# Group norm and attention on eight cores: first image's normalisation by halves, fp32 group sums, fourteen warm-ups, a first high part on two engines, another order in the last output

## The chip, the cores and the metric

The kernel runs on the 8 cores of one Trainium2 chip. Each core takes two of the sixteen images and works by itself; there is no exchange between cores. A core has TensorE (matmuls, PE in the profile), VectorE (DVE), ScalarE (ACT), GpSimd (POOL) and SyncE (SP), which issues every DMA here. The time is the device time in microseconds of the slowest of the eight cores.

## The reference

Per image, x has 512 channels and 1024 tokens:

```python
xg = x.reshape(b, G, c // G, n)              # G = 8 groups of 64 channels, n = 1024 tokens
mean = xg.mean(axis=(2, 3), keepdims=True); var = xg.var(axis=(2, 3), keepdims=True)
xn = ((xg - mean) * rsqrt(var + EPS)).reshape(b, c, n) * gamma[:, None] + beta[:, None]
q, k, v = (einsum('oc,bcn->bon', w, xn) + bias[:, None] for w, bias in ((wq, bq), (wk, bk), (wv, bv)))
attn = softmax(einsum('bci,bcj->bij', q, k) * c ** -0.5, axis=-1)
out = einsum('bcj,bij->bci', v, attn)
return x + einsum('oc,bcn->bon', wp, out) + bp[:, None]
```

## The kernel before

Every large product is done as three f32r products: each operand is kept as a high part (rounded to f32r, names `..._hi`) and a low part (the rest, `..._lo`), and hi x hi, hi x lo and lo x hi are added in PSUM. ScalarE mostly makes the high part by a copy, and VectorE the low part by a subtraction (the helper `low`, L493).

The work of a core, in the order of TensorE:

1. **Warm-ups** (L287): nine matmuls of ones, of no use to the result.
2. **m** = wk^T wq, 48 matmuls of 128 x 128 by 128 x 512 (L272), from `qk_in`, which comes by DMA in four row tiles k. ScalarE makes tile k's high part as one copy of 1024 columns (L392; the first 512 are wk, the others wq), VectorE its low part. For k = 0, 1, 2 TensorE makes four hi x hi matmuls as soon as the high part is there and eight others behind the low part; the last tile's twelve wait for its low part and finish the four banks in turn.
3. **n** = wv^T wp^T in the same way, 48 matmuls from `vp_in`, with the two group sums of the first image set between them (L266). The low part of tile 1 is made by GpSimd (L225).
4. For each image: **y** = m xn (L325), the **scores** y^T xn (L354), **z** = xn^T n (L365), and **v**, the output z^T attn (L379), with the softmax on VectorE and ScalarE in between. Each is cut into tiles of 128 x 512, one bank each, in a ring of six banks. In the first image the first four y tiles are done together, k outermost, so that they can begin with xn's first channel tile.

**The norm of the first image.** x arrives in four tiles of 128 channels. VectorE takes mean and variance of each channel (L518, L520), splits the four means into `sum_hi` and `sum_lo` (`split_sum`, L523 and L493), and TensorE multiplies both with `group_mean`, a 128 x 128 matrix that averages over 64 channels (`group_sum(0, 0)`). VectorE takes the group mean from PSUM, makes deviation and square (L533 to L538), splits again, and a second group sum gives the variance; GpSimd raises it to -1/2 (L229); VectorE makes scale and shift (L550 to L554). Then xn is made tile by tile over all 1024 tokens: tiles 0 and 2 normalised by VectorE (L557), 1 and 3 by ScalarE (L406), high parts by ScalarE (L410), low parts by VectorE. What VectorE does in between in program order is m_lo(2), m_lo(3), vp_lo(2) and vp_lo(3). For the second image the same sums run in the shade of the first image's attention; its two group sums stand behind the first two output tiles of TensorE.

**The last output.** A tile of the output is taken from PSUM with a multiplication by the reciprocal row sums (L737), then bias and x are added (L741), and SP stores it. The last of the sixteen tiles goes in two pieces of 256 columns: scale, add, scale, add.

Each engine runs its own program in the order in which it is written; semaphores are the only ties between them.

Of the kernel before, what the change touches and what calls it, by code (L numbers as in the profile page):

```python
# [8 lines left out]
def groupnorm_attention(nc, x, w_qk, w_vp, wq_t, wk_t, wp, vectors, bias_rows, out):  # L9
# [6 lines left out]
    P = 128  # L16
# [22 lines left out]
    WARM_UPS = 9  # L39
# [12 lines left out]
    with ctx:  # L52
# [15 lines left out]
        group_mean = sb("group_mean", [P, P], f32r)  # L68
        sum_hi, sum_lo = sb("sum_hi", [P, CT], f32r), sb("sum_lo", [P, CT], f32r)
# [47 lines left out]
        vectors_ready = sem("vectors_ready")  # L117
        qk_hi_ready, qk_lo_ready = sem("qk_hi_ready"), sem("qk_lo_ready")
# [14 lines left out]
        sum_hi_ready, sum_lo_ready = sem("sum_hi_ready"), sem("sum_lo_ready")  # L133
# [7 lines left out]
        DVE_NORMALISES = (0, 2)  # L141
# [90 lines left out]
        def _(pe):  # L232
# [55 lines left out]
            pe.wait_ge(mean_filled, P // GC)  # L288
            for k in range(CT - 1):
# [29 lines left out]
            def image(b, more):  # L319
# [69 lines left out]
        def _(act):  # L389
            for k in range(CT):  # L390
# [14 lines left out]
            def normalise(c):  # L405
                act.activation(x_in[:, c, :], x_in[:, c, :], ACT.Identity, bias=x_shift[:, c:c + 1],  # L406
                               scale=x_scale[:, c:c + 1]).then_inc(xn_by_act, 1)

            def split_xn(c):
                act.activation(xn_hi[:, c, :], x_in[:, c, :], ACT.Copy).then_inc(xn_hi_ready, 1)  # L410
# [13 lines left out]
            def image(b, more):  # L424
# [48 lines left out]
                if more:  # L473
                    act.wait_ge(norm_step, NORM_STEPS * (b + 2))
                    for c in range(CT):
                        normalise(c)
                        act.wait_ge(xn_by_act, 2 + CT * b + c + 1)
# [6 lines left out]
        def _(dve):  # L484
# [37 lines left out]
            def split_sum(n, values):  # L522
                dve.tensor_copy(sum_hi[:, :], values).then_inc(sum_hi_ready, 1)  # L523
                dve.wait_ge(sum_hi_ready, n)
                low(sum_lo[:, :], values, sum_hi[:, :]).then_inc(sum_lo_ready, 1)

            def channel_means_out(nb):
                dve.wait_ge(mean_ready, CT * (nb + 1))
                split_sum(2 * nb + 1, mean_var[:, :, 0])

            def group_mean_in(nb):
# [7 lines left out]
                dve.wait_ge(norm_step, NORM_STEPS * nb + 3)  # L539
                split_sum(2 * nb + 2, sqv[:, :])  # L540
# [15 lines left out]
            def normalise(c):  # L556
                dve.tensor_scalar(x_in[:, c, :], x_in[:, c, :], x_scale[:, c:c + 1], x_shift[:, c:c + 1],  # L557
                                  ALU.mult, ALU.add).then_inc(xn_by_dve, 1)

            def split_xn(nb, c):  # L560
                dve.wait_ge(xn_hi_ready, CT * nb + c + 1)
# [62 lines left out]
            dve.memset(group_mean[:, :].bitcast(f32), 0.0).then_inc(mean_zeroed, 1)  # L624
            dve.wait_ge(mean_zeroed, 1)
            for g in range(P // GC):
                rows = slice(g * GC, (g + 1) * GC)
                dve.memset(group_mean[rows, rows].bitcast(f32), 1.0 / GC).then_inc(mean_filled, 1)
# [9 lines left out]
            channel_means_out(0)  # L638
            m_in(2)
            group_mean_in(0)  # L640
            m_in(3)
            group_var_in(0)
# [3 lines left out]
            normalise(DVE_NORMALISES[0])  # L646
            vp_lo(3)
            split_xn(0, 0)
            normalise(DVE_NORMALISES[1])
            for c in range(1, CT):  # L650
                split_xn(0, c)
# [21 lines left out]
            def image(b, more):  # L673
# [57 lines left out]
                def output(n, cols=slice(0, H), drained=None):  # L731
                    w = VJ * b + n
                    outputs = w if drained is None else drained - 1
                    dve.wait_ge(v_filled, w + 1)
                    if outputs > 0:
                        dve.wait_ge(out_ready, outputs)
# [3 lines left out]
                    dve.wait_ge(v_drained, w + 1 if drained is None else drained)  # L740
                    dve.scalar_tensor_tensor(x_res[w % RES][:, cols], turned[:, cols], g_col[:, n % CT:n % CT + 1],  # L741
                                             x_res[w % RES][:, cols], ALU.add, ALU.add).then_inc(out_ready, 1)
# [33 lines left out]
                if more:  # L776
                    channel_means_out(b + 1)
# [39 lines left out]
                if not more:  # L817
                    for n, cols in enumerate(LAST_PIECES):
                        output(VJ - 1, cols, VJ * B + n)
# [35 lines left out]
```

## Time and profile before

| | |
|---|---|
| median of 3 timed runs | 322.01 us (321.68 to 322.82) |
| the profiled execution's own time | 302.57 us |
| its span, slowest core (core 3) | 300.8 us |
| spans of cores 0 to 7 | 298.9, 300.6, 299.1, 300.8, 298.9, 299.6, 300.0, 298.6 us |
| TensorE busy | 291.3 us, 97% of the span |
| VectorE, ScalarE, GpSimd busy | 215.0 (71%), 108.1 (36%), 5.6 us (2%) |
| mean granted TensorE clock | 0.996 to 1.000 of full speed on all cores |

The profile is of one execution and shows the slowest core unless another is named. It tells per engine when an instruction started, how long it took and what ended the idle time before it. The chain of waits goes back from the last instruction, at each step to what released it. Matmuls are pipelined: one of 512 columns is shown with 0.39 us, while the next starts 0.23 us later. The timed runs lie 19.4 us above the profiled execution's time.

### The profile page before, as it was taken

How to read it: one execution, taken by the hardware profiler on the slowest of the kernel's cores; microseconds unless marked ns; L12 is line 12 of the kernel's file. 1: busy time of each engine (PE TensorE's matmuls, PEld its weight loads, DVE VectorE, ACT ScalarE, POOL GpSimd, SP SyncE). 2: the span in 40 equal slices, each digit the busy share in tenths (PEclk: the TensorE clock that was granted, in tenths of full speed). 3: DMA queues.
4: the chain of work that ended last, by engine and by line, in shares of the span. 5: the costliest groups of instructions: out<-in, count | busy, mean ns of one | idle time of the engine just before them, and what ended most of it. 6: DMA issues, size and time to landing. Idle time of an engine off the chain costs nothing.

```text
span 300.8 us, 3351 instructions; the slowest of 8 cores (298.6 to 300.8 us)
## 1 busy us (share of the span) xinstructions
PE 291.3 (97%) x1265; PEld 238.8 (79%) x1265; DVE 215.0 (71%) x414; ACT 108.1 (36%) x159; POOL 5.6 (2%) x8
## 2 busy tenths in 40 slices
PE   6998899999999999999999999999999999999994
PEld 4885688888888888888888888888888888888882
DVE  2696889998689999997898422122899899962232
ACT  3542743122169454614700122222395357300000
POOL 0014000000000000001000000000000000000000
PEclk9999999999999999999999999999999999999999
DMA  6997224082000000005402510000000000034221
GB/s 172 311 342 224 98 77 139 2 271 77 0 2 1 1 2 0 0 0 139 142 1 84 162 35 0 0 2 0 0 0 2 0 1 3 0 115 142 94 70 70
DMA packets 9232, 20.93 MB, mean 70 GB/s; under 512 B 1024, under 2 KB 1280, under 8 KB 9216
## 3 DMA queue, kind: packets, MB, share of 16 engines
q1 hardware_dynamic: 9216, 20.72, 22.2%
q8 instruction: 10, 0.16, 0.2%
q14 instruction: 6, 0.05, 0.0%
HBM read 16.52 MB, written 4.19 MB: 69 GB/s over the span
## 4 chain that ended last, share of the span: by engine, by line
PE 93%; DVE 2%; DMA 2%; POOL 1%; ACT 1%; issue 0%; DVEq 0%; POOLq 0%
PE bank L379 29%; PE bank L354 29%; PE bank L365 14%; PE bank L325 14%; PE bank L272 6%; DMA score<-w_qk 2%; POOL at_lo L225 1%; POOL rstd L229 1%; DVE at_lo L493 0%; ACT at_hi L392 0%; DVE aux L741 0%; ACT at_hi L396 0%; DVE aux L737 0%; DVE x_in L557 0%; ACT m_hi L401 0%
## 5 line engine op out<-in xcount | busy, mean ns | idle before, releaser
L379 PE MATMUL bank<-at_hi,yz_hi 128*128 128x512 f32 x128 | 50.0, 390 | 0.0
L379 PE MATMUL bank<-at_lo,yz_hi 128*128 128x512 f32 x128 | 49.8, 389 | 0.0
L354 PE MATMUL bank<-xn_hi,yz_hi 128*128 128x512 f32 x128 | 49.8, 389 | 0.0
L354 PE MATMUL bank<-xn_lo,yz_hi 128*128 128x512 f32 x128 | 49.8, 389 | 0.0
L354 PE MATMUL bank<-xn_hi,yz_lo 128*128 128x512 f32 x128 | 49.8, 389 | 0.0
L379 PE MATMUL bank<-at_hi,yz_lo 128*128 128x512 f32 x128 | 49.8, 389 | 0.0
L433 ACT ACTIVATE score<-bank,r_col 128x512 f32<-128x512 f32 x32 | 21.7, 686 | 37.6 <-PE bank L354 25.4
L493 DVE TENSOR_TENSOR at_lo<-score,at_hi 128x512 fp32r<-128x512 f32 (+1 forms) x37 | 27.8, 755 | 7.4 <-ACT at_hi L392 7.4
L438 ACT ACTIVATE score<-score 128x512 f32<-128x512 f32 x32 | 20.1, 627 | 25.9 <-DVE score L712 25.9
L379 PEld LDWEIGHTS bank<-at_hi,yz_lo 128*128 128x128 f32 x128 | 24.0, 188 | 5.0
L354 PEld LDWEIGHTS bank<-xn_lo,yz_hi 128*128 128x128 f32 x128 | 24.0, 188 | 5.0
L354 PEld LDWEIGHTS bank<-xn_hi,yz_lo 128*128 128x128 f32 x128 | 24.0, 188 | 5.0
L379 PEld LDWEIGHTS bank<-at_lo,yz_hi 128*128 128x128 f32 x128 | 24.0, 188 | 5.0
L354 PEld LDWEIGHTS bank<-xn_hi,yz_hi 128*128 128x128 f32 x128 | 24.0, 188 | 4.9
L689 DVE TENSOR_TENSOR bank<-score,bank 128x512 f32<-128x512 f32 x24 | 16.6, 691 | 15.8 <-ACT score L433 15.3
L379 PEld LDWEIGHTS bank<-at_hi,yz_hi 128*128 128x128 f32 x128 | 24.0, 188 | 4.9
L451 ACT ACTIVATE yz_hi<-bank,u_col 128x512 fp32r<-128x512 f32 x16 | 10.7, 691 | 46.6 <-PE bank L325 42.5
L737 DVE TENSOR_TENSOR aux<-bank,aux 128x512 f32<-128x512 f32 (+1 forms) x17 | 11.2, 660 | 20.5 <-PE bank L379 19.9
L325 PE MATMUL bank<-xn_hi,m_hi 128*128 128x512 f32 x64 | 24.9, 389 | 0.0
L325 PE MATMUL bank<-xn_lo,m_hi 128*128 128x512 f32 x64 | 24.9, 389 | 0.0
L325 PE MATMUL bank<-xn_hi,m_lo 128*128 128x512 f32 x64 | 24.9, 389 | 0.0
L365 PE MATMUL bank<-n_hi,xn_hi 128*128 128x512 f32 x64 | 24.9, 389 | 0.0
(85 smaller groups left out, 419.2 us busy)
## 6 DMA issues: line engine op xcount, KB each, us to landing
x_in<-x SPq DMA_DIRECT2D x8, 512.0 KB, 9.7
aux<-x SPq DMA_DIRECT2D x16, 256.0 KB, 3.9
out<-aux SPq DMA_DIRECT2D x15, 256.0 KB, 2.6
score<-w_qk SPq DMA_DIRECT2D x4, 512.0 KB, 7.5
aux<-w_vp SPq DMA_DIRECT2D x3, 512.0 KB, 13.2
score<-wq_t SPq DMA_DIRECT2D x1, 1024.0 KB, 12.6
score<-wk_t SPq DMA_DIRECT2D x1, 1024.0 KB, 6.5
score<-wp SPq DMA_DIRECT2D x1, 1024.0 KB, 6.3
```

The costliest lines, as they stand in the source:

```text
L225: pool.tensor_tensor(parts_lo[:, VP + 1, :], vp_in[1], parts_hi[:, VP + 1, :].bitcast(f32), ALU.subtract).then_inc(vp_lo_by_pool, 1)
L272: return pe.matmul(banks[t][:, :], l[:, first + k, tile(t)], r[:, first + k, H:2 * H], start=(k == 0 and m == 0), stop=(k == CT - 1 and m ...
L325: last = pe.matmul(acc(job)[:, :], l, r, start=(k == 0 and n == 0), stop=(k == CT - 1 and n == 2))
L354: last = pe.matmul(acc(first + S0 + n)[:, :], l, r, start=(k == 0 and m == 0), stop=(k == CT - 1 and m == 2))
L365: last = pe.matmul(acc(first + Z0 + t)[:, :], l, r, start=(k == 0 and m == 0), stop=(k == CT - 1 and m == 2))
L379: last = pe.matmul(acc(first + V0 + n)[:, :], l, r, start=(k == 0 and m == 0), stop=(k == NT - 1 and m == 2))
L433: act.activation(score[:, n % NT, :], acc(first + S0 + n)[:, :], ACT.Identity, bias=r_col[:, n % NT:n % NT + 1]).then_inc(s_drained, 1)
L438: act.activation(score[:, t, :], score[:, t, :], ACT.Exp, scale=SCALE).then_inc(exp_ready, 1)
L451: act.activation(y_hi[:, c, half(h)], acc(first + n)[:, :], ACT.Identity, bias=u_col[:, c:c + 1]).then_inc(y_hi_ready, 1)
L493: return dve.tensor_tensor(lo, src, hi.bitcast(f32), ALU.subtract)
L689: dve.tensor_tensor(col_max[:, :], score[:, t, :], col_max[:, :], ALU.max).then_inc(max_taken, 1)
L737: dve.tensor_tensor(turned[:, cols], acc(first + V0 + n)[:, cols], row_sum[n // CT][:, cols], ALU.mult).then_inc(v_drained, 1)
```

## The change

Five things change, and nothing else:

- `WARM_UPS` goes from 9 to 14.
- The first high part of `qk_in` is made in two halves: ScalarE the first 512 columns, VectorE the other 512, with a semaphore of its own, which TensorE and VectorE wait for.
- `split_sum`, `sum_hi` and `sum_lo` go. `group_mean` is fp32, and a group sum is one fp32 product of it with the channel means, or with `sqv`. On VectorE m_lo(2) and m_lo(3) each move one step later. This holds for both images.
- xn of the first image is made by halves of 512 tokens, first of all four tiles, then the second halves of all four. VectorE now normalises tiles 1 and 3, ScalarE 0 and 2. The first four y tiles wait for the first halves alone; the fifth waits for the second halves.
- The last output tile does both scales, then both adds.

```diff
-    WARM_UPS = 9
+    WARM_UPS = 14
...
-        group_mean = sb("group_mean", [P, P], f32r)
-        sum_hi, sum_lo = sb("sum_hi", [P, CT], f32r), sb("sum_lo", [P, CT], f32r)
+        group_mean = sb("group_mean", [P, P])
...
-        DVE_NORMALISES = (0, 2)
+        DVE_NORMALISES = (1, 3)
+        FIRST_XN, ACT_FIRST = NH * CT, NH * (CT - len(DVE_NORMALISES))
...
             def group_sum(nb, n):
-                pe.wait_ge(sum_lo_ready, 2 * nb + n + 1)
+                if n == 0:
+                    pe.wait_ge(mean_ready, CT * (nb + 1))
+                else:
+                    pe.wait_ge(norm_step, NORM_STEPS * nb + 3)
...
-                for part in (sum_hi, sum_lo):
-                    last = pe.matmul(side[nb][:, 0:CT], group_mean[:, :], part[:, :],
-                                     start=(part is sum_hi), stop=(part is sum_lo))
-                last.then_inc(side_filled, 1)
+                values = mean_var[:, :, 0] if n == 0 else sqv[:, :]
+                pe.matmul(side[nb][:, 0:CT], group_mean[:, :], values, start=True, stop=True).then_inc(side_filled, 1)
...
             pe.wait_ge(mean_filled, P // GC)
+            pe.wait_ge(first_hi_by_dve, 1)
...
-                            pe.wait_ge(xn_lo_ready, CT * b + k + 1)
+                            pe.wait_ge(xn_lo_ready, FIRST_XN + CT * (b - 1) + k + 1)
+                        elif b == 0 and n == CT:
+                            pe.wait_ge(xn_lo_ready, CT + k + 1)
...
-            for k in range(CT):
+            act.wait_ge(qk_loaded[0], 16)
+            act.activation(parts_hi[:, QK, 0:H], qk_in[:, 0, 0:H], ACT.Copy).then_inc(qk_hi_ready, 1)
+            for k in range(1, CT):
                 act.wait_ge(qk_loaded[k], 16)
...
-            for c in range(CT):
-                if c in DVE_NORMALISES:
-                    act.wait_ge(xn_by_dve, DVE_NORMALISES.index(c) + 1)
-                else:
-                    normalise(c)
-                    act.wait_ge(xn_by_act, c // 2 + 1)
-                split_xn(c)
+            for h in range(NH):
+                for c in range(CT):
+                    if c in DVE_NORMALISES:
+                        act.wait_ge(xn_by_dve, len(DVE_NORMALISES) * h + DVE_NORMALISES.index(c) + 1)
+                    else:
+                        normalise(c, half(h))
+                        act.wait_ge(xn_by_act, CT // 2 * h + c // 2 + 1)
+                    split_xn(c, half(h))
...
+            dve.wait_ge(qk_loaded[0], 16)
+            dve.tensor_copy(parts_hi[:, QK, H:2 * H], qk_in[:, 0, H:2 * H]).then_inc(first_hi_by_dve, 1)
+            dve.wait_ge(first_hi_by_dve, 1)
...
+                def last_output(n):
+                    w = VJ * b + n
+                    dve.wait_ge(res_loaded[w % RES], 16 * (w // RES + 1))
+                    dve.wait_ge(out_ready, w)
+                    dve.wait_ge(v_filled, w + 1)
+                    for cols in LAST_PIECES:
+                        scaled(n, cols)
+                    for m, cols in enumerate(LAST_PIECES):
+                        dve.wait_ge(v_drained, w + 1 + m)
+                        added(n, cols)
```

VectorE's program between the first image's channel statistics and its first low part of xn, before (bank0 holds the group sums, `m_lo<-bank2` is m_lo(2), `at_lo<-aux` vp_lo(2), `at_lo<-score` vp_lo(3)):

```order
L493 TENSOR_TENSOR m_lo<-bank2,m_hi 128x512
L533 COPY mean_g<-bank0 128x4
L534 TENSOR_TENSOR dev<-mean_var,bank0 128x4
L536 TENSOR_TENSOR sq<-dev 128x4
L538 TENSOR_TENSOR sqv<-sq,mean_var 128x4
L523 CAST sum_hi<-sqv 128x4
L493 TENSOR_TENSOR sum_lo<-sqv,sum_hi 128x4
L493 TENSOR_TENSOR m_lo<-bank3,m_hi 128x512
L544 TENSOR_SCALAR var_g<-bank0 128x4
L493 TENSOR_TENSOR at_lo<-aux,at_hi 128x1024
L550 TENSOR_TENSOR x_scale<-rstd,vec 128x4
```

The same place on VectorE in the changed kernel, whose line numbers are other ones:

```order
L533 TENSOR_TENSOR dev<-mean_var,bank0 128x4
L535 TENSOR_TENSOR sq<-dev 128x4
L537 TENSOR_TENSOR sqv<-sq,mean_var 128x4
L501 TENSOR_TENSOR m_lo<-bank2,m_hi 128x512
L541 TENSOR_SCALAR var_g<-bank0 128x4
L501 TENSOR_TENSOR m_lo<-bank3,m_hi 128x512
L501 TENSOR_TENSOR at_lo<-aux,at_hi 128x1024
L547 TENSOR_TENSOR x_scale<-rstd,vec 128x4
```

The cast and the subtraction are gone, m_lo(2) has moved from ahead of the first group sum's result to behind `sqv`, and m_lo(3) from ahead of `var_g` to behind it.

Further on VectorE, from the first normalisation to the last low part of xn, in the changed kernel (`x_in<-x_in` is a normalisation, `xn_lo` a low part, `at_lo<-score` vp_lo(3); before, all were of 1024 columns, and there were half as many):

```order
L554 TENSOR_SCALAR x_in<-x_in,x_scale,x_shift 128x512
L501 TENSOR_TENSOR at_lo<-score,at_hi 128x1024
L501 TENSOR_TENSOR xn_lo<-x_in,xn_hi 128x512
L554 TENSOR_SCALAR x_in<-x_in,x_scale,x_shift 128x512
L501 TENSOR_TENSOR xn_lo<-x_in,xn_hi 128x512 x3
L554 TENSOR_SCALAR x_in<-x_in,x_scale,x_shift 128x512 x2
L501 TENSOR_TENSOR xn_lo<-x_in,xn_hi 128x512 x4
```

vp_lo(3) has one normalisation of 512 columns ahead of it where one of 1024 stood, and two more normalisations and four more low parts stand ahead of n_lo.

## Rows read from the trace of the kernel before

**Rows 1.** The chain that ended last, shares of the span by engine.

```profile
PE 93%; DVE 2%; DMA 2%; POOL 1%; ACT 1%; issue 0%; DVEq 0%; POOLq 0%
```

**Rows 2.** Core 3's chain in order of time: start us, us, what.

```profile
5.69 1.07 ACT at_hi L392
...
6.89 12.94 PE bank L272 x48
...
21.55 2.40 POOL at_lo L225
...
26.10 0.13 PE bank L266 x2
...
26.91 0.18 DVE sum_hi L523
...
27.28 0.60 DVE m_lo L493
...
28.02 1.93 POOL rstd L229
...
30.65 0.81 DVE x_in L557
31.46 1.15 DVE at_lo L493
...
34.75 21.76 PE bank L325 x96
```

**Rows 3.** Timeline of core 3's TensorE: start us, us, engine, line, operation, count, idle.

```profile
1.46 4.21 PE L287 MATMUL bank<-xn_lo 128*128 128x512 f32 x9 [1.46 <-DVE xn_lo L623]
6.89 2.05 PE L272 MATMUL bank<-at_hi 128*128 128x512 f32 x4 [1.23 <-ACT at_hi L392]
8.73 1.91 PE L272 MATMUL bank<-at_hi,at_lo 128*128 128x512 f32 x4
10.44 1.19 PE L272 MATMUL bank<-at_lo,at_hi 128*128 128x512 f32 x4
```

**Rows 4.** Timeline of core 7's TensorE at the same place.

```profile
5.32 1.16 PE L272 MATMUL bank<-at_hi 128*128 128x512 f32 x4
```

**Rows 5.** Costliest groups: line, engine, operation, shapes, count, busy us, mean ns, idle.

```profile
L438 ACT ACTIVATE score<-score 128x512 f32<-128x512 f32 x32 | 20.1, 627 | 25.9 <-DVE score L712 25.9
```

**Rows 6.** Timeline of core 3's VectorE: last low part of qk_in, last channel statistics.

```profile
13.02 1.23 DVE L493 TENSOR_TENSOR at_lo<-score,at_hi 128x1024 fp32r<-128x1024 f32 x1 [0.70 <-ACT at_hi L392]
...
23.13 0.21 DVE L520 BATCH_NORM_AGGREGATE mean_var<-stats 128x2 f32<-128x12 f32 x1
```

**Rows 7.** Chains of core 6 (first two rows) and core 7 (last).

```profile
5.07 14.37 DMA aux<-w_vp
...
33.90 21.77 PE bank L325 x96
...
4.83 13.32 DMA aux<-w_vp
```

**Rows 8.** Timeline of core 3's TensorE (PEld: weight loads) at the second group sum.

```profile
27.33 0.19 PEld L266 LDWEIGHTS bank<-sum_hi,group_mean 128*128 128x128 f32 x1 [0.51 <-DVE sum_lo L493]
...
27.44 0.19 PEld L266 LDWEIGHTS bank<-sum_lo,group_mean 128*128 128x128 f32 x1
27.46 0.25 PE L266 MATMUL bank<-sum_lo,group_mean 128*128 128x4 f32 x1
```

**Rows 9.** Timeline of core 3's VectorE in the score stage: y_lo(5) to y_lo(7).

```profile
60.38 2.06 DVE L679 SCALAR_TENSOR_TENSOR yz_lo<-bank,u_col,yz_hi 128x512 fp32r<-128x512 f32 x3
```

**Rows 10.** Timeline of core 3's VectorE at the end.

```profile
296.40 0.42 DVE L737 TENSOR_TENSOR aux<-bank,aux 128x256 f32<-128x256 f32 x1 [3.90 <-PE bank L379]
296.93 0.48 DVE L741 SCALAR_TENSOR_TENSOR aux<-aux,g_col 128x256 f32<-128x256 f32 x1
297.52 0.42 DVE L737 TENSOR_TENSOR aux<-bank,aux 128x256 f32<-128x256 f32 x1
298.05 0.48 DVE L741 SCALAR_TENSOR_TENSOR aux<-aux,g_col 128x256 f32<-128x256 f32 x1
```

More of the change, by code:

```diff
@@ L554, in scale_shift, with normalise, split_first_xn @@
                 dve.tensor_tensor(x_shift[:, :], beta, ms[:, :], ALU.subtract).then_inc(norm_step, 1)
-            def normalise(c):
-                dve.tensor_scalar(x_in[:, c, :], x_in[:, c, :], x_scale[:, c:c + 1], x_shift[:, c:c + 1],
+            def normalise(c, h):
+                dve.tensor_scalar(x_in[:, c, half(h)], x_in[:, c, half(h)], x_scale[:, c:c + 1], x_shift[:, c:c + 1],
                                   ALU.mult, ALU.add).then_inc(xn_by_dve, 1)
+            def split_first_xn(c, h):
+                dve.wait_ge(xn_hi_ready, CT * h + c + 1)
+                low(xn_lo[:, c, half(h)], x_in[:, c, half(h)], xn_hi[:, c, half(h)]).then_inc(xn_lo_ready, 1)
             def split_xn(nb, c):
-                dve.wait_ge(xn_hi_ready, CT * nb + c + 1)
+                dve.wait_ge(xn_hi_ready, FIRST_XN + CT * (nb - 1) + c + 1)
                 low(xn_lo[:, c, :], x_in[:, c, :], xn_hi[:, c, :]).then_inc(xn_lo_ready, 1)
@@ L627, in _ @@
                 rows = slice(g * GC, (g + 1) * GC)
-                dve.memset(group_mean[rows, rows].bitcast(f32), 1.0 / GC).then_inc(mean_filled, 1)
+                dve.memset(group_mean[rows, rows], 1.0 / GC).then_inc(mean_filled, 1)
+            dve.wait_ge(qk_loaded[0], 16)
+            dve.tensor_copy(parts_hi[:, QK, H:2 * H], qk_in[:, 0, H:2 * H]).then_inc(first_hi_by_dve, 1)
+            dve.wait_ge(first_hi_by_dve, 1)
             for k in range(CT):
@@ L637, in _ @@
             channel_stats(0, 3)
-            channel_means_out(0)
+            dve.wait_ge(mean_ready, CT)
+            group_mean_in(0)
             m_in(2)
-            group_mean_in(0)
+            group_var_in(0)
             m_in(3)
-            group_var_in(0)
             vp_lo(2)
@@ L645, in _ @@
             dve.wait_ge(norm_step, NORM_STEPS)
-            normalise(DVE_NORMALISES[0])
+            normalise(1, 0)
             vp_lo(3)
-            split_xn(0, 0)
-            normalise(DVE_NORMALISES[1])
+            split_first_xn(0, 0)
+            normalise(3, 0)
             for c in range(1, CT):
-                split_xn(0, c)
+                split_first_xn(c, 0)
+            normalise(1, 1)
+            normalise(3, 1)
+            for c in range(CT):
+                split_first_xn(c, 1)
             for t in range(CT):
@@ L729, in z_in, with scaled, added, output @@
                     low(z_lo[:, t, :], acc(first + Z0 + t)[:, :], z_hi[:, t, :]).then_inc(z_drained, 1)
[L731 to L736, printed above, removed]
+                def scaled(n, cols=slice(0, H)):
                     dve.tensor_tensor(turned[:, cols], acc(first + V0 + n)[:, cols], row_sum[n // CT][:, cols],
                                       ALU.mult).then_inc(v_drained, 1)
-                    dve.wait_ge(res_loaded[w % RES], 16 * (w // RES + 1))
-                    dve.wait_ge(v_drained, w + 1 if drained is None else drained)
-                    dve.scalar_tensor_tensor(x_res[w % RES][:, cols], turned[:, cols], g_col[:, n % CT:n % CT + 1],
-                                             x_res[w % RES][:, cols], ALU.add, ALU.add).then_inc(out_ready, 1)
+                def added(n, cols=slice(0, H)):
+                    res = x_res[(VJ * b + n) % RES][:, cols]
+                    dve.scalar_tensor_tensor(res, turned[:, cols], g_col[:, n % CT:n % CT + 1], res,
+                                             ALU.add, ALU.add).then_inc(out_ready, 1)
+                def output(n):
+                    w = VJ * b + n
+                    dve.wait_ge(v_filled, w + 1)
+                    if w > 0:
+                        dve.wait_ge(out_ready, w)
+                    scaled(n)
+                    dve.wait_ge(res_loaded[w % RES], 16 * (w // RES + 1))
+                    dve.wait_ge(v_drained, w + 1)
+                    added(n)
+                def last_output(n):
+                    w = VJ * b + n
+                    dve.wait_ge(res_loaded[w % RES], 16 * (w // RES + 1))
+                    dve.wait_ge(out_ready, w)
+                    dve.wait_ge(v_filled, w + 1)
+                    for cols in LAST_PIECES:
[3 more added lines that the diff above has]
+                        added(n, cols)
                 for n in range(CT):
@@ L817, in image @@
                 if not more:
-                    for n, cols in enumerate(LAST_PIECES):
-                        output(VJ - 1, cols, VJ * B + n)
+                    last_output(VJ - 1)
             for b in range(B):
```

25 lines of the change are left out of this document (7 added, 18 removed).

## Prediction

> **What bounds the kernel now.** I read the chain of waits by engine first [rows 1]: TensorE holds 93% of the span, so the middle of the kernel can't be shortened by moving work on the other engines; only what stands ahead of TensorE's unbroken stretch, and behind it, can go. The chain in order of time on the slowest core, 3 [rows 2], says where the stretch begins: the first matmuls of the y stage start at 34.75 us and from there TensorE goes on without a wait to 296.4. On every core the part behind that start takes the same time (300.8 - 34.75 = 266.05 on core 3, 300.0 - 33.90 = 266.1 on core 6), so **a core's span is set by when its y stage starts**, plus the tail.
>
> Ahead of 34.75 the chain reads: the 48 matmuls of the m product from 6.89 to 19.83, ScalarE's m_hi and vp_hi(1), GpSimd's subtraction (21.55 to 23.95), eight matmuls, the group sum at 26.10, VectorE's small steps, GpSimd's power (1.93 us), the scale and shift, the normalisation of 1024 columns (0.81), vp_lo(3), the last eight matmuls. From the end of m to the group sum are 26.10 - 19.83 = 6.27 us, from there to y 8.65.
>
> The third view is TensorE by itself at the start [rows 3]. Nine warm-ups on core 3 are followed by an idle gap of 1.23 us (the wait for the first at_hi), and the next four matmuls take 1.84 us to the start of the following four, 0.46 each: that is the 1.2 GHz level. Only at 10.44 does a four take 1.19, its last one's tail included, against 2.05 at 6.89: that is 2.4 GHz. On core 7 [rows 4] the first real matmul follows the warm-ups at 5.32 with no gap, and its four take 1.16: already the fast level. The late cores are the slow ones: the reported time is that of the core whose TensorE got fast last.
>
> **The change part by part.**
>
> *Longer warm-up and the first high part on two engines.* A slow warm-up costs (5.32 - 1.46)/9 = 0.43 us [rows 3, 4], a fast one 0.23. Five more behind the nine (which hand over at about 5.3) end between 6.4 and 7.6. ScalarE's first at_hi, from 5.69, takes 1.07 for 1024 columns [rows 2]; 512 columns of an activation from SBUF take 0.63 [rows 5], so the half is there 0.44 earlier, at 6.3 instead of 6.75. VectorE's half is a copy of 512 columns: at most 0.69, a third of what three two-input operations of that length take [rows 9], at least half of it; either way it ends by 6.4 and VectorE was idle there. So data come before the warm-ups end, the gap of 1.23 us is gone, and real work starts at 7.3 (taken between 6.4 and 7.6, near the slow end since core 3 was slow all that time) instead of 6.89: 0.4 later, but fast. The 48 matmuls at 21.76/96 = 0.227 [rows 2] take 10.9: m ends at 18.2 instead of 19.83, a gain of 1.65. The lo parts keep up: the last of the four, at 13.02 + 1.23 = 14.25 [rows 6], is wanted only for the last 12 matmuls, from 15.5. If the clock rises later than the end of the warm-ups, the gain shrinks by half of the delay.
>
> What is late next: the group sum needs mean_ready, at 23.34 [rows 6], and GpSimd's product, which waits for the landing of the second half-weight w_vp. On core 3 the new group sum would come at 18.2 + 6.27 = 24.5, behind both. On core 6 the chain starts at that very DMA: it lands at 5.07 + 14.37 = 19.44, against 18.15 on core 7 [rows 7]. There m is already done and the clock gives nothing. So core 3's y would come forward, but **core 6, with y at 33.90, is the next slowest**, and gains only what lies behind the group sum.
>
> *Group sums as one fp32 product.* Two casts and subtractions go; on the chain the second pair is 27.28 - 26.91 = 0.37 [rows 2]. The first pair stands ahead of m_lo(2) in the shade of GpSimd. m_lo(2) now covers the wait for the second sum as m_lo(3) did, and m_lo(3) with vp_lo(2) (0.6 + 1.2) lie under the power's 1.93: no cost, with 0.1 to 0.4 us to spare. vp_lo(2) comes some 0.3 later against the group sum, which TensorE doesn't feel, as it waits for vp_lo(3) behind it anyway. I count 0.3. Against it, the price of the fp32 product: no row shows one. A pair of f32r products adds 0.13 on the chain [rows 2] and its two weight loads start 0.11 apart [rows 8]; so one fp32 product lies between one pass (0.1 less) and two further passes (0.22 more). I take 0.1 more for each: one on the chain at the start (the second is covered), two in TensorE's unbroken stretch between the images, 0.3 in all; bounds -0.3 to +0.7.
>
> The Trainium skill (FP8 and Floating Point Precision, TensorE Precision Notes) speaks against this edit: it has true FP32 as four passes through the array. By that the product would be at the upper end, and the sum 0.4 us worse.
>
> *xn by halves.* Ahead of vp_lo(3) VectorE now normalises 512 columns instead of 1024: 0.81 [rows 2] becomes 0.41 (in proportion) to 0.69 (a two-input operation of 512 columns, as above); I take 0.5, a gain of 0.3. The rest is covered: TensorE needs xn_lo(0) only after eight matmuls (1.8 us at 0.227) behind vp_lo(3), and xn's first tile by halves (0.5 + 0.6 on ScalarE, 0.6 on VectorE) is there before. Per k chunk TensorE takes 12 x 0.227 = 2.72 us, VectorE and ScalarE at most 1.3 each for a half tile (0.7 and 0.6). The second halves are wanted 10.9 us later. The six more VectorE operations put n_lo and y_lo at most 0.6 us later; the first bound to feel it is the fourth score tile, which TensorE reaches at 34.75 + 21.76 + 3 x 2.72 = 64.7, while y_lo(5) is done by 61.1 [rows 9]: 3.6 us of cover, so even with TensorE 2 us ahead nothing waits. SP's loads behind vp_lo and GpSimd's two steps keep their order.
>
> *The last output.* Today scale, add, scale, add, each behind a semaphore: starts 296.40, 296.93, 297.52, 298.05, end 298.53 [rows 10]; three gaps of 0.11 each. Two scales and two adds wait for nothing fresh: 0.33 gained at least. Operations in a row also overlap: three of 0.74 take 2.06 [rows 9], 0.08 saved at each of three joints, 0.57 at most. The first store goes out a little later, but well ahead of the second. I take 0.45.
>
> **The sum.** Slowest y start 34.75 -> core 6's 33.90 - 0.3 (casts) - 0.3 (half normalisation) + 0.1 = 33.4, a gain of 1.35; two fp32 sums later +0.2; the tail -0.45. Together 1.6 us: the profiled execution's 302.57 would become 301.0. The median of the timed runs is 322.01, 19.4 above that; I take the difference as constant, so **320.4**.
>
> **The rivals.**
> *A: the loads land evenly.* If the latest landing of the second w_vp is like core 7's 18.15 to 18.7, all cores follow the 24.5 of core 3: y at 34.75 - 1.65 - 0.6 + 0.1 = 32.6, gain 2.15 + 0.25 = 2.4: **319.6**. For it: seven cores of the trace are not held by it past that; against: with eight cores one late landing is enough.
> *B: the warm-ups only stand in the way.* If on some core the clock rises at 10.4 as today, real work starts at 7.5, 0.6 later, and 7 slow matmuls follow: m ends at 19.8, gain nothing; with 0.5 behind the group sum and 0.25 from the rest: **321.2**. For it: nine warm-ups (4.2 us) were not enough on core 3; against: there the engine had idled for 1.23 us, and that gap is closed.
> *C: the fp32 product is slow (slower side).* If its four passes don't overlap, each is a weight load of 0.19 and a product of 0.25 [rows 8] in a row, 1.75 us against 0.23 now, 1.5 more each: 2.7 at the start (0.3 of the second is covered), 3.0 between the images, so 1.9 won without the product turns into 3.8 lost: **325.8**. It decides from 0.55 us more per product. Against it: f32r's loads overlap today [rows 8].
> *D: the first halves don't help y*, because TensorE still waits for vp_lo(3) and the group sum is later than I think: only the tail and some 0.3 remain: **321.3**.
>
> **How the numbers follow.** A run of this kernel tells a change of 0.3% (0.97 us) from none. Forecast 0.48, A 0.25, B 0.12, D 0.08, C 0.05, and 0.02 for something unseen. Faster are the forecast and A, and about a fifth of B and D: 0.77; same the rest of B and D: 0.16; slower C and the unseen: 0.07. The range takes in A with the tail's upper bound and a cheap fp32 product (319.1) and B and D (321.5).
>
> **What would show it.** Right: no idle gap between the warm-ups and the first at_hi matmul on any core, 0.23 us a matmul from 8.5 us at the latest, m ending near 18.2 on core 3, a slowest y start between 32.6 and 33.4 held by w_vp's landing, 0.1 to 0.3 us for a group sum, about 1.7 instead of 2.13 us for the last four VectorE operations. Wrong: slow matmuls beyond 9 us, a group sum of over 0.5 us, TensorE waiting in the y or score stage, or a difference between the profiled and the timed runs that is not constant.

## The result, and the profile after

The changed kernel took **321.1 us** (median of 10 runs, 320.69 to 321.42); the kernel before, in the same comparison, 321.5 us (median of 10, 302.74 to 322.83). By executions at the highest clock that each of them reached, the ratio is **1.0606 (95% 1.0587 to 1.0625)**: two executions of before took 302.8 us and none of the changed kernel did. To read these numbers and everything below: in most executions on record each pair of cores (0 and 1, 2 and 3, 4 and 5, 6 and 7) runs either at the full granted clock or with one stretch of some 160 us at a granted clock of 0.81 (mean near 0.90, "low"), a low pair takes about 20 us longer, and the slowest core is the time. In the first comparison 39 of the changed kernel's 40 pairs were low, and 8 of before's 10 executions had the low time.

The profile of the changed kernel is of such an execution. Busy time by stretch on core 0, in the columns stretch, length, PE, PEld, DVE, ACT, POOL, granted clock, DMA share, GB/s:

```profile
0.00:12.00 12.00, 10.54 (x34) 8.50 (x35) 3.73 (x7) 3.73 (x4) 0.30 (x5) 1.00 0.80 218
20.00:160.00 140.00, 139.06 (x533) 115.14 (x532) 111.08 (x229) 61.15 (x91) 4.41 (x3) 0.81 0.22 66
180.00:310.00 130.00, 130.00 (x575) 107.64 (x574) 73.03 (x134) 39.56 (x64) 0.00 (x0) 1.00 0.14 38
```

The clock falls at 13 to 14 us and comes back at about 175 under the same load. The profile of before had 0.996 to 1.000 throughout. So the two pages of the profile can't be subtracted; the chain of core 0, the slowest core, shows why:

```profile
5.42 14.57 DMA aux<-w_vp
...
21.22 2.40 POOL at_lo L226
...
26.05 0.15 PE bank L270 x2
...
27.71 0.60 DVE m_lo L501
28.31 1.14 DVE at_lo L501
...
29.50 4.58 PE bank L274 x16
34.07 25.21 PE bank L328 x96
...
184.50 21.76 PE bank L328 x96
```

The 96 matmuls of y take 25.21 us where those of the second image, at the full clock, take the 21.76 of [rows 2]. TensorE's start is as forecast: against [rows 3] the idle gap is gone, on every core, and the first products are at 2.4 GHz (core 3; 1.09 us for four, where 2.05 stood):

```profile
1.46 5.26 PE L289 MATMUL bank<-xn_lo 128*128 128x512 f32 x14 [1.46 <-DVE xn_lo L624]
6.55 1.09 PE L274 MATMUL bank<-at_hi 128*128 128x512 f32 x4
```

**At the full clock the changed kernel is the faster one.** Three further sets of runs (1, 2 and 4 below), each on a chip of its own, had executions of it with no low pair: 300.17, 300.37 and 300.93 us, against 302.78, 302.58 and 302.80 for before in the same sets, so 1.9 to 2.6 us less (ratio in set 2 0.9925, 95% 0.9905 to 0.9945; in set 4 0.9946, 0.9925 to 0.9968). With one low pair: 320.16 against 323.12 in set 1 and 320.45 against 322.80 in set 2. The chain of its core 3 at the full clock (set 2) answers to [rows 2]:

```profile
24.40 0.13 PE bank L270 x2
...
28.15 0.55 DVE x_in L554
28.70 1.15 DVE at_lo L501
...
31.99 21.76 PE bank L328 x96
...
124.47 0.12 PE bank L270 x2
```

From the group sum to y are 31.99 - 24.40 = 7.59 us (7.57 to 7.68 on the cores whose chain shows the first sum), against 8.65 before. The product in the middle takes 0.12 us, as the pair did on core 3 before:

```profile
127.23 0.12 PE bank L266 x2
```

### The profile page after: what moved, and what is told of

Its sections match the earlier page's. It is cut to its first block, busy times and chain, and to the rows that moved or that the text cites. A ratio compares the mean times of both kernels' runs of the same rounds, so it can differ in the third digit from the quotient of the medians.

```text
span 319.1 us, 3365 instructions; the slowest of 8 cores (317.4 to 319.1 us)
## 1 busy us (share of the span) xinstructions
PE 312.7 (98%) x1270; PEld 258.4 (81%) x1270; DVE 214.9 (67%) x413; ACT 109.3 (34%) x165; POOL 4.7 (1%) x8
## 2 busy tenths in 40 slices
DMA packets 9232, 20.93 MB, mean 66 GB/s; under 512 B 1024, under 2 KB 1280, under 8 KB 9216
## 4 chain that ended last, share of the span: by engine, by line
PE 90%; DMA 5%; SPq 1%; DVE 1%; POOL 1%; ACT 0%; issue 0%; DVEq 0%; POOLq 0%
PE bank L359 29%; PE bank L384 29%; PE bank L370 15%; PE bank L328 15%; DMA aux<-w_vp 5%; PE bank L274 2%; POOL at_lo L226 1%; SPq L155 1%; DVE m_lo L501 0%; SPq L161 0%; DVE at_lo L501 0%; ACT at_hi L403 0%; SPq L158 0%; DVE aux L740 0%; PE bank L270 0%
## 5 line engine op out<-in xcount | busy, mean ns | idle before, releaser
L359 PE MATMUL bank<-xn_hi,yz_hi 128*128 128x512 f32 x128 | 52.6, 411 | 0.0
L359 PE MATMUL bank<-xn_hi,yz_lo 128*128 128x512 f32 x128 | 52.6, 411 | 0.0
L359 PE MATMUL bank<-xn_lo,yz_hi 128*128 128x512 f32 x128 | 52.6, 411 | 0.0
L384 PE MATMUL bank<-at_hi,yz_hi 128*128 128x512 f32 x128 | 52.3, 409 | 0.0
L384 PE MATMUL bank<-at_lo,yz_hi 128*128 128x512 f32 x128 | 52.1, 407 | 0.0
L384 PE MATMUL bank<-at_hi,yz_lo 128*128 128x512 f32 x128 | 52.0, 407 | 0.0
L359 PEld LDWEIGHTS bank<-xn_hi,yz_lo 128*128 128x128 f32 x128 | 26.0, 203 | 5.3
L359 PEld LDWEIGHTS bank<-xn_lo,yz_hi 128*128 128x128 f32 x128 | 26.0, 203 | 5.3
L370 PE MATMUL bank<-n_hi,xn_lo 128*128 128x512 f32 x64 | 26.3, 411 | 0.0
L370 PE MATMUL bank<-n_lo,xn_hi 128*128 128x512 f32 x64 | 26.3, 411 | 0.0
```

What stands on the lines that cost most here:

```text
L359: last = pe.matmul(acc(first + S0 + n)[:, :], l, r, start=(k == 0 and m == 0), stop=(k == CT - 1 and m == 2))
L370: last = pe.matmul(acc(first + Z0 + t)[:, :], l, r, start=(k == 0 and m == 0), stop=(k == CT - 1 and m == 2))
L384: last = pe.matmul(acc(first + V0 + n)[:, :], l, r, start=(k == 0 and m == 0), stop=(k == NT - 1 and m == 2))
```

## The experiments

Five sets, each on one chip with the kernel before beside it (set 3 stands further down); medians of the executions with no low pair, the medians of all where there is none, and the count of low pairs:

| set | kernel | us, full clock (executions) | low pairs |
|---|---|---|---|
| 1 | before, 9 warm-ups | 302.78 (3) | 23 of 76 |
| 1 | before, 14 | none; 323.55 (6) | 19 of 24 |
| 1 | changed, 14 | 300.17 (2) | 5 of 28 |
| 1 | changed, 9 | 300.89 (6) | 0 of 24 |
| 2 | before, 9 | 302.58 (8) | 8 of 56 |
| 2 | changed, 5 | 301.74 (8) | 0 of 32 |
| 2 | changed, 9 | 300.74 (5) | 3 of 28 |
| 2 | changed, 14 | 300.37 (3) | 4 of 24 |
| 2 | changed, 20 | 301.36 (6) | 1 of 28 |
| 4 | before, 9 | 302.80 (5) | 7 of 44 |
| 4 | changed, 14 | 300.93 (6) | 0 of 24 |
| 4 | vp_lo(2) ahead of m_lo(3) | 301.33 (5) | 2 of 24 |
| 4 | split sums, new order | 300.98 (6) | 0 of 24 |
| 4 | vp_lo(3) ahead of xn | 300.57 (5) | 1 of 24 |
| 5 | before, 9 | 302.74 (4) | 12 of 44 |
| 5 | before, 14 | none; 323.47 (10) | 30 of 40 |
| 5 | vp_lo(3) ahead of xn | 300.07 (3) | 4 of 28 |

Four executions in sets 2 and 4, of 343 to 345 us, had two low pairs each, one of them at a mean of 0.82, so low for nearly all of the span; they count as two low pairs.

### The level of the clock, and the warm-ups

Both kernels again, and each with the other's number of warm-ups:

```diff
-    WARM_UPS = 14
+    WARM_UPS = 9        # 5 and 20 too; in the kernel before: 9 to 14
```

> The changed kernel once more, beside the kernel before on the same chip. Executions come at two levels of mean granted TensorE clock, about 0.90 (some 321 us) and about 1.00 (some 302 us). Theory 1, the level has nothing to do with the change: the changed kernel shows both levels here, and at the same level it is 0.5 to 2.4 us faster: about 300.5 at 1.00 against 302.7, about 321.0 at 0.90 against 321.9. Theory 2, the change itself brings the lower level on (longer and denser work at the start on all cores): it never comes above 0.91, every run lies at 320.5 to 321.5, and the kernel before is at 302.7 in some.

> The kernel before against itself, for its profile and for how far two equal kernels differ. If its profile is at a mean granted clock of about 0.90, it should show the same shape as that of the changed kernel: a clock of 0.81 from about 14 us for some 160 us, then 1.00. Both theories expect 321.9 at 0.90 and 302.7 at 1.00, and a difference of no more than 0.3 us at the same level.

> The changed kernel with 9 warm-ups instead of 14. Theory 1 (the level is not the change's): both levels possible, and at the same level 1.0 to 1.7 us slower than with 14, as the late cores wait idle behind the warm-ups and run their first matmuls at 1.2 GHz. Theory 2 in its first form (the longer warm-up brings the lower clock on): this kernel is at 1.00 in some of its runs, near 302.

> The kernel before with 14 warm-ups and nothing else. Theory 1: both levels possible, at the same level 0.9 to 1.5 us faster than the kernel before: the idle gap between warm-ups and the first real matmul is closed, and the m product ends near 18.2 instead of 19.8 on the late cores. Theory 2 in its first form: never above 0.91. If the warm-ups only stand in the way (rival B), no faster than before by over 0.3 us.

Set 1 settles the sign: at either level the changed kernel is the faster one, by 2.6 and 3.0 us. Nine warm-ups in place of fourteen cost the changed kernel 0.7 us here and 0.4 in set 2, less than the 1.0 to 1.7 expected. The level looked like the warm-ups' doing: 9 to 14 took before from 1.2 low pairs an execution to 3.2. A second chip was to confirm it by dose:

> The changed kernel with 5 warm-up matmuls instead of 14, nothing else touched. The earlier runs show that pairs of cores run at a granted clock of about 1.0 or of about 0.9 (a long stretch at 0.81), and that a pair at 0.9 makes the run some 20 us longer. Theory (the longer warm-up raises the chance of that stretch): none or next to none of the 24 or so pairs low, and all times at the full clock; the first real matmuls then run at the lower level, so m ends later and the time is 301 to 302 us (9 warm-ups gave 300.9). Rival (the level is chance, or goes with the chip and the hour): the same share of low pairs as in the other three runs of this job. Rival on the start (the clock before the first product is of no account): 300.2, as with 14.

> The changed kernel with 9 warm-ups again, which had 0 of 24 pairs low and 300.9 us. Theory (the warm-up's length sets the chance): again no or one pair low, 300.6 to 301.3. Rival (chance, or chip and hour): a share of low pairs like that of the runs with 14 and 20 in this job, so some times near 320.5.

> The changed kernel as it is, 14 warm-ups, a third time: 39 of 40 pairs were low in the first comparison, 5 of 28 in the second. Theory: more low pairs than with 5 and 9 warm-ups, fewer than with 20; runs with no low pair at 300.1 to 300.3, the others at 319.9 to 321.4. Rival (chance, or chip and hour): the same share as the other three.

> The changed kernel with 20 warm-ups, six more, which end some 1.3 us later at 2.4 GHz and so after the first high part is ready on most cores. Theory: half or more of the pairs low, and nearly every time near 320 to 322; a run with all pairs at the full clock 300.3 to 301, since the first product starts later but the landing of w_vp, not m, bounds the slowest core. Rival (chance, or chip and hour): the same share of low pairs as with 5, 9 and 14.

The dose shows no trend: 20 warm-ups gave 1 low pair of 28, 9 gave 3. So for the changed kernel that theory fell, and I repeated the edit in the kernel before:

> The kernel before with 14 warm-ups instead of 9, a second time; in its first job 19 of its 24 pairs of cores stood at the low level against 23 of 76 for the kernel before with 9 on the same chip, while on another chip 5 to 20 warm-ups in the changed kernel made no difference (0 of 32, 3 of 28, 4 of 24, 1 of 28). Theory (the longer warm-up raises the share of low pairs): clearly more low pairs than the kernel before in this job, over half if that has a quarter. Rival (the level goes with the chip and the execution, not with the kernel): about the same share as the kernel before in this job. At the full clock both expect 301.4 to 302.2, 0.6 to 1.2 us less than before, by the earlier m.

It held there again, 1.1 low pairs an execution with 9 warm-ups and 3.0 with 14. In sets 1 and 5 together none of the 16 executions with 14 had under two low pairs, and 22 of the 30 with 9 had at most one. So what 14 warm-ups give the kernel before at the full clock could not be seen. At the low level they gave nothing: 323.55 and 323.47 us, against 323.21 and 323.14 for its low executions with 9, though more pairs were low. Cores 0, 4 and 6 of the profile with 14 in set 5 (span, mean clock):

```profile
core 0: 321.3 us, clock 0.906
...
core 4: 300.2 us, clock 0.999
...
core 6: 319.6 us, clock 0.904
```

and the stretches 14:34 and 40:160 of core 0 and then of core 6:

```profile
14.00:34.00 20.00, 17.59 (x76) 13.33 (x75) 16.73 (x36) 10.18 (x12) 4.32 (x2) 1.00 0.71 244
40.00:160.00 120.00, 120.00 (x461) 100.03 (x460) 94.56 (x199) 48.44 (x72) 1.01 (x1) 0.81 0.17 44
```

```profile
14.00:34.00 20.00, 18.67 (x70) 14.37 (x70) 16.71 (x35) 8.95 (x11) 4.32 (x2) 0.81 0.71 229
40.00:160.00 120.00, 120.00 (x461) 100.04 (x460) 95.52 (x200) 48.38 (x72) 1.01 (x1) 0.81 0.16 43
```

The stretch begins at 11 to 14 us or some 2 us into y, near 36, and lasts some 160 us either way. The early one costs less (319.6 against 321.3 us), since TensorE waits for other things in the start: it is busy for 17.59 of the 20 us from 14 to 34 at the full clock and for 18.67 at 0.81.

At the full clock the dose does show what a warm-up is worth. Core 3 with 5 warm-ups:

```profile
1.46 2.50 PE L289 MATMUL bank<-xn_lo 128*128 128x512 f32 x5 [1.46 <-DVE xn_lo L624]
7.12 2.05 PE L274 MATMUL bank<-at_hi 128*128 128x512 f32 x4 [3.16 <-ACT at_hi L396]
8.96 1.91 PE L274 MATMUL bank<-at_hi,at_lo 128*128 128x512 f32 x4
```

Behind 3.16 us of idleness the products start at 1.2 GHz; the 48 take 13.51 us, against some 10.9 with 14 or 20 warm-ups. Fourteen is the best of the four: with 20 the first product comes at 8.3 us on core 0, where its two operands were there by 6.0, and 1.0 us is given back.

### Undoing one part

Set 3 landed on a chip where cores 4 to 7 fell to 0.81 together, again and again, for 10 to 20 us at a time, in every execution but one (before 313.94 us). Its four kernels had no unchanged base beside them, so the traces carry the verdicts.

```diff
-                    for cols in LAST_PIECES:
-                        scaled(n, cols)
                     for m, cols in enumerate(LAST_PIECES):
+                        if m > 0:
+                            dve.wait_ge(out_ready, w + m)
+                        scaled(n, cols)
                         dve.wait_ge(v_drained, w + 1 + m)
                         added(n, cols)
```

> The changed kernel with the tail of before: scale, add, scale, add on the halves of the last output, all else as changed. All cores at the full clock give 300.2 to 300.5 for the changed kernel, so by that. Theory (the tail is a chain on the slowest core and nothing covers it): the traces show 2.13 us from the last product to the last add before and 1.54 after, so 0.5 to 0.6 more, 300.8 to 301.0. Rival (the store that follows the last add sets the end, and starts no earlier): 300.2 to 300.5.

It took 311.72 us. VectorE's last operations on core 3 of this run, and then of the changed kernel (set 2):

```profile
296.11 0.42 DVE L740 TENSOR_TENSOR aux<-bank,aux 128x256 f32<-128x256 f32 x1 [3.99 <-PE bank L384]
...
297.56 0.48 DVE L745 SCALAR_TENSOR_TENSOR aux<-aux,g_col 128x256 f32<-128x256 f32 x1
```

```profile
293.74 0.76 DVE L740 TENSOR_TENSOR aux<-bank,aux 128x256 f32<-128x256 f32 x2 [3.99 <-PE bank L384]
294.41 0.87 DVE L745 SCALAR_TENSOR_TENSOR aux<-aux,g_col 128x256 f32<-128x256 f32 x2
```

1.93 against 1.54 us from first start to last end: the order alone is worth 0.39; the other 0.20 against the 2.13 of [rows 10] come from the gaps between them, 0.11 us each there and 0.03 to 0.04 here. From the last end to the span's end it is 2.26 here and 2.42 there, so part of it is given back behind the store's issue.

xn by whole tiles again (`DVE_NORMALISES = (0, 2)`, the code of before):

> The changed kernel with the first image's xn by whole tiles again (VectorE normalises tiles 0 and 2 whole, the splits are of 1024 columns). Theory (the low part of w_vp's last chunk, which VectorE makes right behind its first normalisation, is PE's last wait before y): the whole normalisation takes 0.81 us where the half takes 0.55, so y starts some 0.3 us later on every core and the run at the full clock is 300.5 to 300.8. Rival (xn itself is the last wait, as the change seems to assume): a whole normalisation, cast and low part take about 2.7 us where the halves take 1.8 us, so 0.6 to 0.9 more, 300.9 to 301.3. Rival (w_vp's chunks cover all): 300.2 to 300.5.

311.83 us, without one execution of 598.6 us at the full clock that I can't explain. The first theory held: VectorE's normalisation ahead of vp_lo(3) took 0.81 us where the half takes 0.55, vp_lo(3) remained PE's last wait, and the stretch to y became 7.9 to 8.0 us, against 7.6 to 7.7 in the kernel just above, whose start is the changed one's.

```diff
-            dve.wait_ge(mean_ready, CT)
-            group_mean_in(0)
+            channel_means_out(0)
             m_in(2)
-            group_var_in(0)
+            group_mean_in(0)
             m_in(3)
+            group_var_in(0)
```

(with the two f32r parts and two products of before):

> The changed kernel with the group sums as before: VectorE splits them into two fp32r parts and PE adds two products. Theory (the fp32 product takes as long as the two fp32r ones, 0.13 us on the chain at the start, so the edit's worth is VectorE's two short operations): the first pair is covered by PE's pass over w_vp's second chunk, the second pair of 0.18 and 0.16 us with its gaps lies on the path, so 0.3 to 0.5 more, 300.5 to 301.0. Rival (the fp32 product costs 0.1 us more each, as the prediction took it, and four of them are on the path): 0.0 to 0.1 less or more, 300.2 to 300.5. Rival (PE's wait for w_vp's low parts covers the sums altogether): 300.2 to 300.5 as well, with y's start unmoved in the chain.

312.22 us, the longest of the set, and 8.41 to 8.45 us from the group sum to y: 0.75 more, double what the two operations cost. The trace shows the rest: GpSimd's power (`rstd`) takes 1.92 us here and 1.01 in the changed kernel. The last part undone:

```diff
-            act.activation(parts_hi[:, QK, 0:H], qk_in[:, 0, 0:H], ACT.Copy).then_inc(qk_hi_ready, 1)
-            for k in range(1, CT):
+            for k in range(CT):
...
-            dve.wait_ge(qk_loaded[0], 16)
-            dve.tensor_copy(parts_hi[:, QK, H:2 * H], qk_in[:, 0, H:2 * H]).then_inc(first_hi_by_dve, 1)
-            dve.wait_ge(first_hi_by_dve, 1)
```

> The changed kernel with the first high part of w_qk made by ScalarE alone. ScalarE's half takes 0.64 us and the whole about 1.05. Theory (the slowest cores are set by w_vp's landing or by the end of the warm-ups, not by the first high part): 0.0 to 0.2 more, 300.2 to 300.6, with the first product of real data later only on the cores on which the low part behind the high part is the first wait. Rival (the first high part is on the path of the slowest core): 0.4 more, 300.6 to 300.9.

311.63 us. PE had to wait for the whole high part on two cores (0.33 and 0.69 us), on six the warm-ups still ended last. Where data come early the part is off the path; the run can't price it.

### What the power waits for

The same 128 x 4 power, on core 3 of the kernel before and then of the changed kernel (set 2), with what VectorE did beside it:

```profile
27.79 0.15 DVE L544 TENSOR_SCALAR var_g<-bank 128x4 f32<-128x4 f32 x1
27.86 1.21 DVE L493 TENSOR_TENSOR at_lo<-aux,at_hi 128x1024 fp32r<-128x1024 f32 x1
28.02 1.92 POOL L229 TENSOR_TENSOR rstd<-var_g,half_neg 128x4 f32<-128x4 f32 x1 [4.09 <-DVE var_g L544]
...
30.06 0.16 DVE L550 TENSOR_TENSOR x_scale<-rstd,vec 128x4 f32<-128x4 f32 x1 [0.98 <-POOL rstd L229]
```

```profile
25.77 0.15 DVE L541 TENSOR_SCALAR var_g<-bank 128x4 f32<-128x4 f32 x1
25.84 0.68 DVE L501 TENSOR_TENSOR m_lo<-bank,m_hi 128x512 fp32r<-128x512 f32 x1
26.00 1.01 POOL L230 TENSOR_TENSOR rstd<-var_g,half_neg 128x4 f32<-128x4 f32 x1 [3.79 <-DVE var_g L541]
26.43 1.22 DVE L501 TENSOR_TENSOR at_lo<-aux,at_hi 128x1024 fp32r<-128x1024 f32 x1
27.57 0.15 DVE L547 TENSOR_TENSOR x_scale<-rstd,vec 128x4 f32<-128x4 f32 x1
```

Before, the power ended 0.87 us behind the end of vp_lo(2), whose two inputs lie in SBUF. Now it starts beside m_lo(3), which reads one input from PSUM. It ends only 0.49 us behind m_lo(3), so it did not wait for that operation's end and then run for 0.87 us, although the two operations differ in length too; and vp_lo(2), which now begins 0.43 us into it, doesn't lengthen it. By these rows what counts is what VectorE has under way when the power starts. The trace of before held the sign: the power of the second image, which starts beside an operation with one input in PSUM, takes 1.01 us on every core (core 3):

```profile
137.13 0.69 DVE L737 TENSOR_TENSOR aux<-bank,aux 128x512 f32<-128x512 f32 x1
137.18 1.01 POOL L229 TENSOR_TENSOR rstd<-var_g,half_neg 128x4 f32<-128x4 f32 x1 [107.23 <-DVE var_g L544]
```

In the changed kernel VectorE's scale (L547) waits no longer for the power, which ends at 27.01, but for VectorE's own two low parts ahead of it. Two edits of the changed kernel test this, first the exchange alone, then the split sums with the new order kept, beside their base:

```diff
-            m_in(3)
             vp_lo(2)
+            m_in(3)
             scale_shift(0)
```

> The changed kernel as it is, on the chip on which the next three run, as their base. From the first group sum to the start of y every core took 7.6 us in its traces at the full clock and 8.65 in those of before. Expected of both theories: 7.6 us again, some 2.2 to 2.6 us under before at the same level of the clock; the share of low cores is left open.

> The changed kernel with two operations of VectorE exchanged: the low part of w_vp's third chunk (both inputs in SBUF, 1.22 us) ahead of the low part of m's last tile (one input in PSUM, 0.68 us), so that the first of them runs beside GpSimd's power, as in the kernel before. Theory (the power waits for a VectorE operation that has both inputs in SBUF): GpSimd's power takes 1.9 us instead of 1.0, VectorE's scale starts 0.4 to 0.5 us later, and from the group sum to y are 8.0 us instead of 7.6; the run is 0.3 to 0.5 us longer. Rival (the power took 1.9 us before for another reason, for instance what stood ahead of it): 1.0 us, and 7.6 us or less to y, no longer run.

> The changed kernel with the split group sums of before, but with VectorE's operations in the order of the changed kernel, so that the low part of m's last tile still stands beside GpSimd's power. With the order of before as well the stretch from the group sum to y was 8.4 us. Theory (that edit's gain is two things: the split's own two operations and the power's partner): the power takes 1.0 us and the stretch 7.9 to 8.0 us, 0.37 more than the changed kernel's 7.6; the run 0.3 to 0.4 us longer. Rival (it is the split alone): 8.4 us, 0.8 us longer.

The exchange brought the power back to 1.92 us on every core (core 0):

```profile
26.65 1.21 DVE L501 TENSOR_TENSOR at_lo<-aux,at_hi 128x1024 fp32r<-128x1024 f32 x1
26.81 1.92 POOL L230 TENSOR_TENSOR rstd<-var_g,half_neg 128x4 f32<-128x4 f32 x1 [3.88 <-DVE var_g L541]
```

with 8.07 to 8.19 us to y on the cores held by the first sum. The run's median is 0.40 us longer, but the two sets of times overlap (300.76 to 301.38 us, the base 300.67 to 302.16), so the traces carry this verdict too. The split in the new order kept the power at 1.01; its stretch was 7.92 to 7.95 on such cores, 0.34 more, which the run (0.05) hardly shows: in the base's profile w_vp, landing at 20.16 us on core 4, held up the slowest core. So the stretch's 1.05 us are three things: the second pair of split operations, 0.37; the half normalisation, 0.81 - 0.55 = 0.26; and the power's partner, the rest, 0.4 to 0.5.

The Trainium skill (SBUF — State Buffer, Who interferes with whom) says that a VectorE instruction with two SBUF inputs contends with a GpSimd instruction that reads SBUF, and that one with at most one SBUF input, outside the two-port modes, does not. The trace agrees: 1.92 and 1.01 us.

### A version with an earlier y

vp_lo(3) is PE's last wait before y, and the chain shows VectorE's normalisation ahead of it:

```diff
-            normalise(1, 0)
             vp_lo(3)
+            normalise(1, 0)
```

> The changed kernel with VectorE's low part of w_vp's last chunk ahead of its first normalisation instead of behind it. Theory (PE's last wait before y is that low part, and xn has time to spare): it comes 0.5 us earlier, PE goes through its last sixteen matmuls with hardly a wait, y starts 0.4 to 0.6 us earlier (7.0 to 7.2 us behind the group sum), and the run is 0.4 to 0.6 us shorter, near 299.8 at the full clock. Rival (xn is as late as that low part): y then waits for xn's first low part, 7.5 us, and no gain.

> The changed kernel with the low part of w_vp's last chunk ahead of VectorE's first normalisation, on another chip. In its first job it was 0.36 us under the changed kernel and 2.2 us under before, at the full clock. Theory (PE's last wait before y): from the group sum to y 7.25 us on most cores again, and 2.3 to 3.0 us under before at the same level of the clock. Rival (the 0.36 us was the landing of w_vp in that job): 2.0 to 2.6 us under before, as the changed kernel was in its own jobs.

Core 3 (set 4), from the second group sum to y:

```profile
25.55 0.13 PE bank L270 x2
...
26.46 1.14 DVE at_lo L501
...
27.65 3.96 PE bank L274 x16
31.61 21.76 PE bank L328 x96
```

The last 16 matmuls go through nearly unbroken (16 x 0.227 = 3.63), now behind vp_lo(2). From the first sum to y are 7.23 to 7.40 us, where 7.0 to 7.2 were expected. The run's median is 0.36 us under the changed kernel beside it, just short of the 0.4 to 0.6 expected, and the two sets of times overlap slightly (300.36 to 300.86 us against 300.67 to 302.16). In set 5 it took 300.07 us, 2.67 under before; the changed kernel wasn't run there.

## Why the prediction was wrong

**The step that failed** is "I take the difference as constant". The 19.4 us between the profiled 302.57 and the timed 322.01 were no overhead: a run's time lies 1.8 us above its longest span at either level (302.57 to 300.8, and 320.87 to 319.1), and the rest must have been a low pair of cores: the spans of those timed executions are not on record, but in sets 1, 2, 4 and 5 every execution of before beyond 322 us had a low pair and none at 302 to 304 us had one. The level is drawn anew in each execution, so that the first comparison set low executions beside two at the full clock, and came out as 1.0606. 321.1 lies in the range given, but by luck of that draw. I had named the sign of it ("a difference between the profiled and the timed runs that is not constant") and gave it no chance of its own.

**The cause of that draw is open.** That 14 warm-ups make low pairs more frequent is shown for the kernel before, on two chips, and not why; in the changed kernel sets 1, 2 and 4 had 9 low pairs of 76 with 14 warm-ups, fewer than before's 38 of 176. Why the first comparison had 39 of 40 isn't explained; before's pairs there aren't on record. The ratio itself needs no cause: if two of twenty executions are at the full clock by chance, both fall to before in 45 of 190 deals, about one in four. Nor is it explained why the two low medians lie only 0.5 us apart there (321.61 and 321.10), where sets 1 and 2 have 3.0 and 2.35.

**The terms, at the full clock** (1.6 forecast, 1.9 to 2.6 measured):
- *Start, -0.85 up to the group sum.* Right in kind: no gap on any core, m ends at 18.09 on core 3 of set 2 (18.2 forecast), and the slowest y, 32.91 in set 2 and 33.53 in set 4, hangs on w_vp's landing. The size went with that landing: the group sum of the core with the slowest y, 26.10 in [rows 2], came at 25.05 in set 1 and at 25.93 in set 4, 1.05 and 0.17 earlier.
- *Casts -0.3, half normalisation -0.3, product +0.1.* Too small: 0.5 became 1.05. "m_lo(3) with vp_lo(2) (0.6 + 1.2) lie under the power's 1.93: no cost" took the power as fixed, while the new order itself shortened it to 1.01; the two low parts no longer lie under it but hold up the scale behind them.
- *Middle, +0.2.* The fp32 product cost nothing, 0.12 on the chain as before. The Trainium skill (FP8 and Floating Point Precision, TensorE Precision Notes) has true FP32 as four passes, by which a cost was to be expected; the trace shows two matmul records for the product, as for the pair before, and the same 0.12.
- *Tail, -0.45.* Right: the four operations gained 0.59, and some 0.15 of it was lost behind them; from y to the end core 0 went from 266.1 to 265.7 (set 2), 0.4.
- *Rivals.* A's time at the full clock (2.4 less) came closest, but by the power, not by even landings: w_vp's second piece still landed at 18.1 to 20.2 us where it held a core, and in set 2 a later piece, at 24.2, held the slowest. B, C and D were wrong: no core was slow beyond 8.5 us, the product was cheap, and y came forward.

## What to carry to other kernels

Before adding a profiled gain to a timed median, find out what lies between the profile and the median; if it is a level of the clock, compare executions of one level, by pairs of cores. An operation's length in a trace holds what ran beside it: when an edit changes an engine's neighbours, price the neighbour's operation anew, and look whether the same operation stands elsewhere in the trace with another length. Put the operand that the critical matmul waits for ahead of work that has time to spare.

## What the runs showed of the hardware that was not expected

- The low stretch falls on pairs of cores: one pair of a die at 0.999 beside one at 0.904. It lasted some 160 us and ended under an unchanged load; on the chip of set 3 the four cores of one die fell together instead, in pieces of 10 to 20 us. The Trainium skill (TensorE: Matmul & The Clock Gate, Part 1) tells of a peak-current limit at 13/16 of the clock for a whole die while the load lasts; the level agrees (0.81), the whole die does on the chip of set 3 alone, and the duration doesn't.
- A 128 x 4 power on GpSimd takes 1.01 us when it starts beside a VectorE operation with one PSUM input and 1.92 when it starts beside one of 1024 columns with two SBUF inputs.
- A 128 x 4 group sum takes 0.12 us on TensorE's chain as one fp32 product and as two f32r products.
